# Layer 1's experts in three groups of sequences instead of two, in a two-layer recurrent mixture-of-experts kernel

## What was changed

Layer 1 has the groups [0], [1] and [2, 3]: 15, 15 and 23 blocks in place of 23 and 23. Tables, bases and semaphore counts are made for five groups. `PACE` is changed in steps 26 to 47 and once late, `BETWEEN` (half blocks between the stages of layer 0) in a few places, some first steps in `AT` are other ones, the output gathers of sequences 0 and 1 for example from step 64 in place of 86 and 93, and ScalarE may hold 8.5 in place of 7.2 in a step. `"single"` is 44 in both.

```diff
@@ -1,15 +1,22 @@
 P, B, S, J, C, E, K = 128, 8, 512, 4, 4, 8, 2
 NP, JJ = B // 2, 8
 BLOCK, BT = 256, 2
-PAIRS = [[0], [1, 2, 3], [0, 1], [2, 3]]
+PAIRS = [[0], [1, 2, 3], [0], [1], [2, 3]]
+NG = len(PAIRS)
 LEAD = 8
-OPENED = [o for o in range(4) if PAIRS[o]]
+OPENED = list(range(NG))
+
+
+def layer_of(o):
+    return min(o // 2, 1)
+
+
 NTH = {o: i for i, o in enumerate(OPENED)}
-LEADS = [{PAIRS[o][0] for o in OPENED if o // 2 == i} for i in range(2)]
+LEADS = [{PAIRS[o][0] for o in OPENED if layer_of(o) == i} for i in range(2)]
 LP = max(len(p) for p in PAIRS)
 BLOCKS = [(len(p) * 2 * S * K - E) // BLOCK + E if p else 0 for p in PAIRS]
 ROWS = [len(p) * 2 * S // BLOCK + 1 if p else 0 for p in PAIRS]
-FIRST = [sum(E * r + 1 for r in ROWS[:o] if r) for o in range(5)]
+FIRST = [sum(E * r + 1 for r in ROWS[:o] if r) for o in range(NG + 1)]
 NB, TH = max(BLOCKS), max(ROWS) - 1
 WROW = 2 * C * P + C + P
 NS, HALF, SET = 16, 8, 4
@@ -19,7 +26,7 @@
 def units():
 
     out = []
-    for o in range(4):
+    for o in OPENED:
         shared = {0: range(LEAD), 2: range(LEAD, 2 * B)}.get(o, ())
         out += [("shared", *divmod(i, 2)) for i in shared]
         out += [("block", o, k) for k in range(BLOCKS[o])]
@@ -27,20 +34,20 @@
 
 
 AT = {
-    "gap": 4,
+    "gap": 3,
     "scatter": [2, 2, 1, 2],
     "flight": 2,
     "landing": 6,
-    "gather0": [21, 23, 25, 31, 34, 33],
-    "chain": [6, 9, 33, 41, 45, 45],
-    "route1": [1, 13, 21, 14],
+    "gather0": [21, 23, 25, 27, 31, 30],
+    "chain": [6, 9, 33, 41, 42, 45],
+    "route1": [1, 13, 21, 17],
     "dt": [3, 16, 38, 52, 75, 89, 105],
-    "gather1": [86, 93, 103, 99, 112, 110, 118, 106],
-    "chain2": [94, 96, 93, 102, 117, 121, 123, 119],
+    "gather1": [64, 64, 86, 91, 112, 114, 116, 106],
+    "chain2": [66, 68, 90, 98, 116, 121, 123, 118],
     "single": 44,
 }
-PACE = "22222222222222222222222212222110233212222132132211121222121211221121023211310222223212222132122222321222222213221222220322321311"
-BETWEEN = "10200111021111111221121011111111112020101111111121111111111100001001001020000"
+PACE = "22222222222222222222222221121121121121121121131121121122121211221121023211310222223212222132122222321222222213221222220322321311"
+BETWEEN = "10200111021011121221121011111111112020101111111121111111111100001001101020000"
 NTH_OF = {LEAD: 0, LEAD + BLOCKS[0]: 1}
 
 SENDS = {3: 1, 5: 2, 7: 3}
@@ -48,7 +55,7 @@
 GM_STAGES = ("logits", "rank", "r_in", "v_in", "open", "x1T", "logits1", "dt", "set", "project")
 GM_HELD = {"logits": "route", "rank": "place", "logits1": "route1", "set": "lo", "open": "table"}
 
-ROOM = {"DVE": 4.5, "ACT": 7.2, "POOL": 5.0}
+ROOM = {"DVE": 4.5, "ACT": 8.5, "POOL": 5.0}
 COST = {
     "weigh_a": [("ACT", 1.6)], "weigh_a2": [("ACT", 1.6)], "tanh": [("ACT", 0.7)], "tanh2": [("ACT", 0.7)], "xn1": [("ACT", 2.0)],
     "x1T": [("ACT", 0.6)], "dt": [("ACT", 1.4)], "soft": [("ACT", 4.6)], "set": [("ACT", 0.6)], "project": [("ACT", 0.6)],
@@ -64,7 +71,7 @@
 
 UNITS = units()
 ORD = {m: i for i, m in enumerate(m for m, u in enumerate(UNITS) if u[0] == "block")}
-ENDS = [LEAD + BLOCKS[0]] + [2 * B + sum(BLOCKS[:o + 1]) for o in (1, 2, 3)]
+ENDS = [LEAD + BLOCKS[0]] + [2 * B + sum(BLOCKS[:o + 1]) for o in OPENED[1:]]
 
 
 def plan():
@@ -308,7 +315,7 @@
             (1, ("place", 1, p))])[-1] + 1
         w = AT["scatter"][p]
         sent[p] = put(t, [(1, *scatters(1, p)[w * i:w * i + w]) for i in range(8 // w)])[-1]
-        for g in range(2):
+        for g in range(NG - 2):
             if p == PAIRS[2 + g][-1]:
                 t = put(t, [(1, ("open", 1, g)), (0, ("table", 1, g)), (1, ("table2", 1, g)), (1, ("table3", 1, g)), (1, ("yslot", 1, g))])[-1] + 1
                 padded = put(t, [(1, *pads(1, g)[i:i + 4]) for i in range(0, E, 4)])[-1]
@@ -430,7 +437,7 @@
 
     ident, tri, ones = sb("ident", [P, P]), sb("tri", [P, P]), sb("ones", [P, P])
     iota16 = sb("iota16", [P, JJ * K, E])
-    basee, thr, kk, kb = sb("basee", [P, 4, E]), sb("thr", [P, E, TH]), sb("kk", [1, NB, E]), sb("kb", [1, 4, NB])
+    basee, thr, kk, kb = sb("basee", [P, NG, E]), sb("thr", [P, E, TH]), sb("kk", [1, NB, E]), sb("kb", [1, NG, NB])
     cols, rw = sb("cols", [P, 4]), sb("rw", [P, E])
     CA = 1
     CGB = CA + NS
@@ -489,7 +496,7 @@
     cnt, ge, nb, up_to, delta = (sb("cnt", [P, E]), sb("ge", [P, E, TH]), sb("nb", [P, E]), sb("up_to", [P, E]), sb("delta", [P, E]))
     le, ek, sub = sb("le", [1, NB, E]), sb("ek", [1, NB]), sb("sub", [1, NB])
     rowf, ewf, padf = sb("rowf", [1, NB]), sb("ewf", [1, NB]), sb("padf", [1, E])
-    rows, ewi, pads = sb("rows", [1, 4, NB], U32), sb("ewi", [1, 4, NB], U32), sb("pads", [1, 4, E], U32)
+    rows, ewi, pads = sb("rows", [1, NG, NB], U32), sb("ewi", [1, NG, NB], U32), sb("pads", [1, NG, E], U32)
 
     wst = [sb(f"wst{i}", [P, WROW]) for i in range(WST)]
     xg = [sb(f"xg{i}", [P, BT, P]) for i in range(XST)]
@@ -511,7 +518,7 @@
     masks = abar[:, 3, 0:2 * P].rearrange("p (m n) -> p m n", n=P)
     picks = abar[:, 2, :].rearrange("p (m n) -> p m n", n=P)
 
-    xg_d = nc.dram_tensor("rows_in", (FIRST[4], P, BT * P), F32, kind="Internal").ap()
+    xg_d = nc.dram_tensor("rows_in", (FIRST[NG], P, BT * P), F32, kind="Internal").ap()
     xg_row = xg_d.rearrange("r p (j d) -> (r p j) d", d=P)
     yg_d = {o: nc.dram_tensor(f"rows_out{o}", (BLOCKS[o], P, BT * P), F32, kind="Internal").ap() for o in OPENED}
     yg_row = {o: d.rearrange("r p (j d) -> (r p j) d", d=P) for o, d in yg_d.items()}
@@ -572,7 +579,7 @@
         return layer * B + b
 
     def group_of(layer, p):
-        return next(o for o in (2 * layer, 2 * layer + 1) if p in PAIRS[o])
+        return next(o for o in OPENED if layer_of(o) == layer and p in PAIRS[o])
 
     def gathered(r):
         if r < 2:
@@ -594,7 +601,7 @@
             o = 2 * layer + g
             if e == 0:
                 sp.wait_ge(table_made, NTH[o] + 1)
-            at = sp.value_load(pads[0:1, o, e:e + 1], min_val=0, max_val=FIRST[4] * BLOCK - BLOCK)
+            at = sp.value_load(pads[0:1, o, e:e + 1], min_val=0, max_val=FIRST[NG] * BLOCK - BLOCK)
             sp.dma_start(xg_row[bass.ds(at, BLOCK), :].rearrange("(p j) d -> p (j d)", p=P), zero[:, :]).then_inc(pad_out, 16)
 
         def fetch(m):
@@ -604,10 +611,10 @@
                 sp.wait_ge(spare_out, 16 * len(OPENED))
                 sp.wait_ge(pad_out, 16 * E * (NTH[o] + 1))
                 for i in range(2):
-                    pairs = (o // 2 * NP + PAIRS[o][-1] + 2 - i) // 2
+                    pairs = (layer_of(o) * NP + PAIRS[o][-1] + 2 - i) // 2
                     if pairs:
                         sp.wait_ge(scattered[i], 16 * JJ * K * pairs)
-            row = sp.value_load(rows[0:1, o, k:k + 1], min_val=0, max_val=FIRST[4] - 1)
+            row = sp.value_load(rows[0:1, o, k:k + 1], min_val=0, max_val=FIRST[NG] - 1)
             ew = sp.value_load(ewi[0:1, o, k:k + 1], min_val=0, max_val=E - 1)
             if q >= XST:
                 before = next(n for n in ORD if ORD[n] == q - XST)
@@ -1671,7 +1678,7 @@
     head = np.repeat(np.arange(HEADS), D_HEAD)
     same_head = head[:, None] == head[None, :]
     own = (np.arange(P) // SET % HEADS)[:, None] == head[None, :]
-    first, rows_of = np.asarray(FIRST[0:4]), np.asarray(ROWS)
+    first, rows_of = np.asarray(FIRST[0:NG]), np.asarray(ROWS)
     out = {
         "x": i["L0_attn_x"],
         "cols0": np.concatenate([columns(i["L0_attn_time_decay"]), columns(i["L0_attn_time_mix_v"]),
```

## The program it belongs to

```python
x = L0_attn_x                                   # (8, 512, 128)
xn = _layernorm(x)
s = _L0_attn_ref(xn, ...)                       # decaying sum, gated
g = _silu(_L0_ffn_ref(xn, ...))                 # shared expert + top 2 of 8 experts (relu)
x = x + s * g
xn = _layernorm(x)
s = _L1_attn_ref(xn, ...)                       # h = exp(dt*A)*h + (dt*x)*B; y = h.C; 16 states a channel
g = _silu(_L1_ffn_ref(xn, ...))                 # top 2 of 8 experts (gelu), weighed, layer norm
x = x + s * g

def _moe_forward(x, gate_w, gate_b, w1, b1, w2, b2, ln_g, ln_b):
    logits = (x @ gate_w + gate_b) / TEMP
    topk_vals, topk_idx = jax.lax.top_k(logits, TOP_K)
    keep = jax.nn.one_hot(topk_idx, E, dtype=jnp.bool_).any(-2)
    gate_probs = jax.nn.softmax(jnp.where(keep, logits, -jnp.inf), axis=-1)
    h = jax.nn.gelu(jnp.einsum('bsd,edf->bsef', x, w1) + b1, approximate=False)
    expert_out = jnp.einsum('bsef,efd->bsed', h, w2) + b2
    out = jnp.einsum('bse,bsed->bsd', gate_probs, expert_out)
    ...
```

## The kernel as it stood

| | |
|---|---|
| median of 3 runs | 904.06 us (901.21 to 905.88) |
| profiled execution | 899.58 us, its span 897.8 us |
| busy, share of span | PE 74%, PEld 61%, DVE 71%, ACT 51%, POOL 53% |
| mean granted clock of TensorE | 0.834 |
| chain that ended last | PE 40%, POOL 17%, issue 15%, DVE 14%, ACT 7% |
| `hid` activations (four a block) | x368 |

### Its profile

How to read it: one execution, slowest core, us unless ns; L and a number is a source line. 1 busy time by engine, 2 the same in 40 slices (tenths; PEclk the granted TensorE clock), 3 DMA queues, 4 the chain that set the end, 5 groups by cost and what they waited for, 6 DMA issues and landing times.

```text
span 897.8 us, 13572 instructions
## 1 busy us (share of the span) xinstructions
PE 664.6 (74%) x3700; PEld 543.2 (61%) x3700; DVE 638.7 (71%) x1411; ACT 461.9 (51%) x982; POOL 471.7 (53%) x405
## 2 busy tenths in 40 slices
PE   3898995896899998556634799997789897834211
PEld 2887895785788987433321488885678686711101
DVE  4562642356768765779999798788546876999895
ACT  1645442555686664454531765647466857545112
POOL 2374454240032467557857526757136535778861
PEclk9999998797899999675555798899999998955555
DMA  5234664564577651133204755665756675523112
GB/s 160 94 118 146 188 215 158 192 186 133 179 227 209 191 183 39 38 90 93 71 24 123 219 153 160 185 203 157 233 173 198 199 236 167 157 59 100 50 41 59
DMA packets 87874, 130.27 MB, mean 145 GB/s; under 512 B 12532, under 2 KB 63605, under 8 KB 87798
## 3 DMA queue, kind: packets, MB, share of 16 engines
q1 hardware_dynamic: 54786, 95.03, 35.6%
q0 software_dynamic: 8192, 16.79, 6.2%
q10 hardware_dynamic: 24820, 17.58, 6.1%
HBM read 83.21 MB, written 29.36 MB: 125 GB/s over the span
## 4 chain that ended last, share of the span: by engine, by line
PE 40%; POOL 17%; issue 15%; DVE 14%; ACT 7%; DMA 3%; SPq 3%; ACTq 0%; DVEq 0%; POOLq 0%
PE PH L757 14%; PE PY L767 13%; POOL rows_in L1146 7%; POOL xin L1168 4%; POOL y L1179 3%; PE GX L682 2%; DVE hb L1491 2%; PE PB L789 2%; ACT abar L1018 2%; DVE hb L1486 2%; PE PC L789 2%; PE GM L786 1%; DVE hb L1501 1%; DMA bc<-hl 1%; DVE z L1410 1%
## 5 line engine op out<-in xcount | busy, mean ns | idle before, releaser
L1179 POOL TENSOR_TENSOR y<-y,hb 128x512 f32<-128x512 f32 x120 | 154.4, 1287 | 202.0 <-DVE hb L1501 199.8
L938 ACT ACTIVATE hid<-PH,wst 128x256 f32<-128x256 f32 x368 | 152.9, 471 | 138.5 <-PE PH L757 136.6
L757 PE MATMUL PH<-xgT,wst 128*128 128x256 f32 x736 | 186.2, 399 | 18.9 <-ACT xgT L924 16.5
L767 PE MATMUL PY<-wst,hid 128*128 128x128 f32 x1472 | 184.9, 280 | 5.1 <-DVE yb L1400 5.1
L767 PEld LDWEIGHTS PY<-wst,hid 128*128 128x128 f32 x1472 | 180.7, 197 | 12.4 <-issue 6.1
L1146 POOL DMA_INDIRECT rows_in<-xr,slot x128 | 135.5, 1059 | 87.6 <-issue 68.5
L1491 DVE TENSOR_TENSOR_SCAN hb<-abar,hb 128x512 f32<-128x512 f32 x128 | 168.7, 1318 | 0.6
L757 PEld LDWEIGHTS PH<-xgT,wst 128*128 128x128 f32 x736 | 142.0, 200 | 42.2 <-issue 23.7
L789 PE MATMUL PB<-bc,pick 128*128 128x512 f32 x128 | 82.8, 647 | 89.5 <-DVE hb L1486 83.1
L1168 POOL DMA_INDIRECT xin<-rows_out,yslot x96 | 111.8, 1165 | 48.2 <-issue 39.9
L1400 DVE TENSOR_TENSOR yb<-PY,wst 128x256 f32<-128x256 f32 x92 | 38.9, 422 | 117.1 <-PE PY L767 116.5
(11 more groups left out here) (197 smaller groups left out, 996.5 us busy)
## 6 DMA issues: line engine op xcount, KB each, us to landing
wst<-in_ew SPq DMA_DIRECT2D x92, 578.0 KB, 4.1
bc<-hl SPq DMA_DIRECT2D x128, 128.0 KB, 2.7
xg<-rows_in SPq DMA_DIRECT2D x92, 128.0 KB, 3.1
rows_out<-yb ACTq DMA_DIRECT2D x92, 128.0 KB
rows_in<-zero SPq DMA_DIRECT2D x36, 128.0 KB, 5.9
rows_in<-xr,slot POOLq DMA_INDIRECT x128
xres<-in_x ACTq DMA_DIRECT2D x8, 256.0 KB, 3.9
x<-xres ACTq DMA_DIRECT2D x8, 256.0 KB, 2.8
```

Of the source, the lines that this page charges most:

```text
L757: last = pe.matmul(PH[h][:, i * BLOCK:(i + 1) * BLOCK], w_first(w, 2 * h + i), x, start=True, stop=True)
L767: last = pe.matmul(PY[:, j * P:(j + 1) * P], hid[m % 2][c][:, j * P:(j + 1) * P], w_second(w, c), start=c == 0, stop=c == C - 1)
L938: last = act.activation(hid[m % 2][c][:, :], PH[h][:, i * BLOCK:(i + 1) * BLOCK], ACT.Relu if layer0(m) or m not in ORD else ACT.Gelu, bia ...
L1179: pool.tensor_tensor(y[b % 2][:, :], y[b % 2][:, :], hb[t % HST][:, :], ALU.add).then_inc(y_sum, 1)
```

## Timing with the edit

New time over old: 1.0098, so slower.

The changed kernel took 910.23 us (median of 8 runs, 909.36 to 915.69), the kernel before 903.79 us beside it: 1.0098 times as long (95% interval 1.0072 to 1.0124), so 6.4 us slower. All eight runs of the changed kernel lie above all eight of the kernel before (898.49 to 905.88). The profiled execution of the changed kernel took 912.57 us and its span is 910.8 us, 13.0 us above the profiled span before. The profiled execution before was 4 us under its median and this one 2 us above its own, so about half of those 13 us belongs to these two executions and not to the change.

What follows compares the result with a forecast made beforehand. VectorE was taken to set the pace before 505 us, TensorE in the last group with VectorE behind it, and ScalarE to overfill the hole. Sum: 904 + 10 + 3 - 5 - 4 = 908 us, range 886 to 924.

Steps and rivals of the forecast that it cites:

- the steps behind it: Between 505 and 630 us: eight blocks go but two output chains come in, counted as 3 us more.
- the last group: Layer 1's final 23 blocks, kept: output chains gone from there, 5 us back by less waiting between the engines.
- the tail: End of the kernel: 4 us back, because part of a third output chain moves forward.
- The hole: Stretch between the two layers' blocks, from about 420 to 505 us, TensorE little used: fifteen blocks put there cost 10 us.
- 95 of 90 us: ScalarE's load before 505 us: activations and table switches, 24 + 33 us, beside the 38 it has in some 90.
- third table: One more table for the added group, put at 5 us of VectorE's work before 505 us.
- two output chains: Output work coming in between 505 and 630 us, estimated at about 8 us of VectorE each.
- The eighth of its work: After 505 us TensorE loses about an eighth of its work, where it was not alone in setting the pace.
- The strongest rival: TensorE sets the steps after 505 us: up to 30 us back, ending near 886; faster overall was given 0.39.

## Review

### Why the prediction was right in its sum, and wrong in where the time goes

The prediction was 908 us, 10 us lost where TensorE had been idle, 3 lost in the steps behind it, 9 given back in the last group and in the tail. The median went from 903.8 to 910.2. Direction and size held; several steps did not, and that the sum held is in part luck. The forecast was also nearly even between slower (0.42) and faster (0.39).

**The main cause of the loss.** The change puts fifteen blocks where TensorE was little used and takes eight away where it was busy, and the engines around TensorE make the fifteen cost more than the eight give back. The fifteen cost 7.8 us: with them left out, and nothing else changed, the 24 scan steps of that stretch took 121.6 in place of 129.4 us, and the kernel 909.2 in place of 917.2. The eight are gone from just ahead of the last group, in scan steps 75 to 82. Those steps then took 10.8 us less (35.0 in place of 45.8, with the output chains in their old steps), but the ten steps behind them, in which the last group starts, took 8.2 to 9.7 us more (61.3 to 62.7 in place of 53.0, in three kernels), which leaves 1.2 to 2.6 us of gain. In the changed kernel itself, with the output chains moved into them, the same 18 steps took 104.8 in place of 98.9 us. And about 4 to 6 us went in the first 30 steps, through the new tables of the order. Against that stand the 6 us that moving the output chains forward gives back in the tail.

**The hole, forecast at +10, measured +6.9 and, by leaving the blocks out, 7.8.** The size was nearly right, and the reason was not shown. I had added up ScalarE, 95 of 90 us with its table switches, and taken it for the limit. The switches came as forecast (45 loads in place of 29), but ScalarE was busy 101.6 of 129 us and so not full; and with 13 of the switches taken away by batching the decays the stretch took 128.8 in place of 128.9 us. The batch that came in for them stood in the way itself (18.0 in place of 13.0 us in the three steps where it runs), so this doesn't say what the switches cost alone. What the traces show is VectorE: 3.9 us more work (fifteen evictions of 0.42 us are 6.3) and 4.2 us more idle time, 4.4 us of it in waits for products of the blocks, which there are not when the blocks are left out. The 5 us that I had put for a third table were not there: it stands ahead of the hole, and with three groups but the old tables of the order the 30 steps that hold it took 151.2 us, before the change 151.3.

**The steps behind it (54 to 83), forecast at +3, measured -7.1.** The forecast put two output chains of about 8 us of VectorE each into these steps. The 8 us were an estimate with no measured number behind it; the tail, which lost two chains, had 15.5 us less for VectorE, which bears it out. Their place was wrong: only the gathers and the first half of one chain stand there, so that VectorE's busy time stayed (116.60, then 117.30) while TensorE's fell from 127.85 to 105.86. The -7.1 itself is uncertain: a kernel that differs only in when earlier decays are made, and has the same order in these steps, took 145.9, as long as the kernel before. What is firm is the part from step 75 on, where the blocks are gone: 38.7 in place of 45.8 us, in both. The eighth of its work that TensorE was to lose after 505 us was 7% (280.6 us busy from 503 us to the end of the last step's stretch, then 261.3 from 517 on).

**The last group, forecast at -5, measured +12.3: the step that failed.** The forecast was that two output chains would be gone from here. They are not: the two run in steps 79 to 91, most of that behind the group's start at 83, and two more came forward into it, so that VectorE had 94.94 us to do in place of 86.06. That is not what made it slow, though: with the chains in their old steps the stretch took 134.8 us. I had taken the group's 23 blocks as unchanged because their number was, and had not asked what TensorE would do just ahead of them. Nothing, was the answer: the last pair is routed no earlier, since the scan steps decide when its rows exist, while the blocks ahead of it are eight fewer. The granted clock fell to 0.54, the first eight products took 3.62 us where those of a later block take 1.89, and the first rows were waited for 6.3 us, where before there was no such wait. A batch of eight decays in front of the first activations made a wait of 6.5 us; it stood there before too, with 3.5. With the second group spread over the empty steps this stretch took 128.3 us, 7.7 less, and with the decays batched as well 129.0, which is 3.6 less than with batched decays alone; five kernels with the gap took 132.6 to 136.3. So the gap does slow the start. But filling it gained nothing: the steps ahead took 9.8 us more, and step 106 began at 791.6 us in both.

Some 5 us of the 12.3 are left against the kernel before, and their cause is open. The order of the last group isn't quite the same either: before, its first steps also held the end of the group ahead, and it ran half a block later in each step from there. In scan steps 93 to 96, for one, all kernels with three groups took 19.6 to 21.4 us where the kernel before took 15.0, and the changed kernel's trace has VectorE waiting 7.05 us there for the products of a block. No run separates this.

**The tail, forecast at -4, measured -6.0.** Right in its reason: with the chains back in their old place it took 98.1 us, as before the change (97.8), in place of 91.8.

**The first 30 steps, forecast at nothing, measured +5.7.** The sum has no term for them and gives no reason. With the old tables the 5.7 us are gone (151.2), in all five other kernels with the new ones they are there (155.3 to 157.3 us). 2.8 us of them come in the first five steps. Which entry does it was not tried; `PACE` differs from step 24 on, not from 26, and the order between the layers and the first steps of stages differ too.

**The strongest rival**, that TensorE sets the steps behind the hole and eight blocks less give up to 30 us back, falls: steps 54 to 106 took 269.5 us before and 270.3 to 278.5 in all seven kernels with three groups. (30 us less the hole's 10 would also have given 884, not the 886 that were put down.)

The misses had opposite signs, 10 us too dark behind the hole and 17 too bright in the last group, so the sum is better than its parts. The differences by steps are from one profiled execution each and add up to 13.0 us, where the medians differ by 6.4. Kernels with the same order in a stretch lay up to 7.1 us apart in it, the start of step 0 wanders from 229.8 to 233.7, and for the kernel before there is one profile. So a few microseconds of each difference may be one execution's luck, and this stays open; firm are those that several kernels repeat: the hole (121.6 and 122.0 without the blocks, 128.8 to 132.3 with them at the new pace), the gap and the start behind it, the tail and the first 30 steps.

### What to carry to other kernels

In this kernel an idle engine was room for work only as far as the engines that feed it and empty it had room in the same steps: price what is moved there by them, not by the idle time (here 7.8 us for fifteen blocks in a TensorE that was busy 64 of 122 us). Where rows are padded per group, a split group is more work; count it at once (here 99 blocks for 92). And when work is moved forward, look at the stretch that it leaves behind: if what follows can't begin sooner, a gap opens, and the work behind the gap starts on an empty pipeline and, here, at a granted clock of 0.54. What the gap gained (10.8 us) its end took back but for 1 to 3 us. And before a difference between two profiles is explained, find a stretch that two kernels pass in the same order: here it took 138.8 us in one and 145.9 in the other.

### What the runs showed that I had not expected

- Batching eight decays, to save 13 table loads of 1.28 us, gained nothing: ScalarE's work in the hole fell from 101.6 to 84.1 us, and the stretch stayed at 128.8 us. The batch of some 5 us stands in front of the activations that TensorE waits for; that it costs what the switches saved is the likely reading, and no run shows the two apart.
- The same fifteen blocks, up to three half blocks a step, made the hole 156.7 us long, and with mostly one or two a step 128.9. VectorE waited 30 us for products that stood in or behind them. (Other entries of the schedule changed with the pace; the waits speak for the pace.)
- In steps 54 to 106 the blocks' cost could be moved but not saved: 138.8 + 136.0 us with the gap, 148.6 + 128.3 without it, and with the decays batched 145.9 + 132.6 and 145.2 + 129.0.
